# Eight output buffers and a store distance of seven units in the second part of a two-layer convolution kernel

**Trace summary.** One profiled execution on the slowest core, in us unless ns is written; L12 is line 12 of the kernel. 1 busy time (PEld: TensorE's weight loads), 2 busy tenths in 40 slices (PEclk: granted clock), 3 DMA queues, 4 the chain that ended last, 5 costly groups with the idle time before them and its releaser, 6 DMA issues.

```text
span 626.4 us, 8065 instructions; the slowest of 8 cores (618.5 to 626.4 us)
## 1 busy us (share of the span) xinstructions
PE 535.6 (85%) x2914; PEld 238.3 (38%) x2914; DVE 502.9 (80%) x583; ACT 410.2 (65%) x453; POOL 131.9 (21%) x69
## 2 busy tenths in 40 slices
PE   0029799999899999999999996879989798889896
PEld 0013234434344434334344442335444344444443
DVE  3687999889999799998799853688768676777684
ACT  0035767878777878786879773876676666676760
POOL 1026333434333434343434300000000000000000
PEclk9999999999999999999999999779999999999999
DMA  8983999999999999966474649999999999999987
GB/s 229 310 247 82 301 261 260 256 247 240 256 261 237 273 286 264 252 163 177 119 192 112 181 128 218 259 276 333 305 332 304 311 320 296 327 330 304 326 293 239
DMA packets 113132, 158.32 MB, mean 253 GB/s; under 512 B 7373, under 2 KB 86093, under 8 KB 113093
## 3 DMA queue, kind: packets, MB, share of 16 engines
q1 hardware_dynamic: 104160, 124.26, 75.1%
q10 hardware_dynamic: 8933, 33.56, 14.0%
HBM read 77.90 MB, written 67.11 MB: 231 GB/s over the span
## 4 chain that ended last, share of the span: by engine, by line
PE 45%; DMA 30%; DVE 9%; SPq 7%; ACT 4%; issue 4%; POOL 1%; DVEq 0%; ACTq 0%; POOLq 0%
PE acc L401 32%; DMA x<-y 22%; PE acc L417 8%; SPq L292 4%; DMA x<-in_xb 3%; PE acc L482 3%; DVE halves L762 3%; DMA sides<-halves 3%; DVE yst L851 2%; SPq L253 2%; DVE xbn L683 2%; ACT halves L596 2%; DMA y<-yst 2%; ACT x L601 1%; DVE yst L775 1%
## 5 line engine op out<-in xcount | busy, mean ns | idle before, releaser
L401 PE MATMUL acc<-halves,weights 128*128 128x512 f16 x1152 | 264.3, 385 | 8.9 <-DVE weights L755 5.6
L482 PE MATMUL acc<-x,sign 128*128 128x512 f16 x584 | 179.9, 391 | 27.5 <-ACT x L622 20.5
L401 PEld LDWEIGHTS acc<-halves,weights 128*128 128x128 f16 x1152 | 109.3, 99 | 158.4 <-issue 29.2
L834 DVE TENSOR_TENSOR x<-halves,x 128x2048 f16<-128x2048 f32 (+2 forms) x39 | 84.1, 2157 | 52.9 <-ACT x L601 46.7
L596 ACT ACTIVATE halves<-x,shift_n,gain_y 128x2048 f32<-128x2048 f32 (+1 forms) x35 | 72.4, 2069 | 62.0 <-DMA x<-y 62.0
L762 DVE SCALAR_TENSOR_TENSOR halves<-x,gain,halves 128x1040 f16<-128x1040 f32 x64 | 96.2, 1503 | 20.2 <-ACT halves L526 20.1
L366 POOL TENSOR_TENSOR mixed<-x 128x1040 f32<-128x1040 f32 x32 | 65.6, 2049 | 142.3 <-DVE halves L762 127.0
L683 DVE BATCH_NORM_STATS2 xbn<-x 128x6 f32<-128x508 f32 (+1 forms) x128 | 79.1, 667 | 15.5 <-DMA x<-in_xb 15.3
L775 DVE SCALAR_TENSOR_TENSOR yst<-acc,unscale,half 128x1024 f32<-128x1024 f32 x64 | 81.7, 1276 | 11.3 <-issue 6.0
L482 PEld LDWEIGHTS acc<-x,sign 128*128 128x128 f16 x584 | 53.5, 99 | 82.0 <-ACT x L622 27.3
L534 ACT ACTIVATE half<-acc,level,unscale 128x1024 f32<-128x1024 f32 x32 | 38.5, 1204 | 67.9 <-PE acc L401 34.8
(11 more groups left out here) (83 smaller groups left out, 351.4 us busy)
## 6 DMA issues: line engine op xcount, KB each, us to landing
x<-y SPq DMA_DIRECT2D x73, 512.0 KB, 24.4
y<-yst SPq DMA_DIRECT2D x32, 1024.0 KB, 8.3
x<-in_xb SPq DMA_DIRECT2D x56, 520.0 KB, 7.0
y<-yst ACTq DMA_DIRECT2D x26, 896.0 KB, 11.8
sides<-halves SPq DMA_DIRECT2D x192, 65.0 KB, 4.9
y<-mixed ACTq DMA_DIRECT2D x9, 896.0 KB, 12.5
x<-in_xb SPq DMA_DIRECT2D x8, 585.0 KB, 7.6
bandf<-in_band SPq DMA_DIRECT2D x8, 384.0 KB, 6.2
```

Source lines behind the costliest of these rows:

```text
L401: mm = nc.tensor.matmul(sums(part)[:, a:a + 4, :], wt[k % 2][:, w:w + P], part_rows(src[r])[:, a:a + 4, j:j + J_OUT], start=starts and j = ...
L482: mm = nc.tensor.matmul(out, wt, src[:, c0 + tap - 1:c1 + tap - 1, 1:1 + J_OUT], start=first, stop=last)
L834: nc.vector.tensor_tensor(dst[:, ws, 1, cs, 1:1 + J_OUT], src, dst[:, ws, 0, cs, 1:1 + J_OUT], ALU.subtract).then_inc(ready, 1)
```

**Starting point.**

- time, median of 3: 628.91 us
- profiled execution, its time: 628.22 us
- its span, slowest core (core 7): 626.4 us
- spans of the 8 cores: 618.5 to 626.4 us
- TensorE, VectorE, ScalarE, GpSimd busy: 85%, 80%, 65%, 21%
- first pass of the second part (L608): at 391.79 us
- last sum ends, last stores issued: 620.6 us, 620.7 us

**Task.**

```python
x = x + _L0_conv_ref(_gn(x), L0_conv_w)                     # depthwise 13x13, reflect padding
x = x + _L1_conv_ref(_gn(x), L1_conv_weight, L1_conv_bias)  # dense 8x8 channels, 3x3, edge padding, signs x mean |w|

def _gn(v, G=4, eps=1e-5):   # mean and variance of 2 channels x 1024 x 1024
    ...
    return ((g - m) / jnp.sqrt(s + eps)).reshape(v.shape)
```

**Modification.** The output buffers become eight: five are slices of tensors that are free once the first part has been computed (`mixed`, `halves`, `sides`, the two half tiles, the weights), and three are those of `yst`. The pairs of half tiles and of weight buffers are each allocated as one tensor for this. Store u - 7 follows the split of unit u, where store u - 4 did. Sum u waits for store u - 8; sums 0 to 4 wait for no store, and sums 5 to 7 for the tile store that last used their buffer.

```diff
+HELD = 7
-        half = [sb(f"half{s}", [P, PY]) for s in range(2)]
+        halves_y = sb("halves_y", [P, 2 * PY])
+        half = [halves_y[:, s * PY:(s + 1) * PY] for s in range(2)]
...
-        weights = [sb(f"weights{s}", [P, 2 * NW], F16) for s in range(2)]
+        both_weights = sb("both_weights", [P, 4 * NW], F16)
+        weights = [both_weights[:, s * 2 * NW:(s + 1) * 2 * NW] for s in range(2)]
...
-        yout = [yst[:, s * UC:(s + 1) * UC] for s in range(3)] + [mixed[:, 0:UC]]
+        yout = [mixed[:, 0:UC], halves[:, 4 * UC:6 * UC].bitcast(F32), sides[:, 0:2 * UC].bitcast(F32),
+                halves_y[:, 0:UC], both_weights[:, 0:2 * UC].bitcast(F32)]
+        FREE_OUT = len(yout)
+        yout += [yst[:, s * UC:(s + 1) * UC] for s in range(Y_TILES)]
+        NO = len(yout)
...
         def unit_stored(u):
-            twice = (u % 4 == 0) + (u == UNITS - 1)
-            return stored[u % 4], 16 * (u // 4 + 1 + twice)
+            twice = (u % NO == 0) + (u == UNITS - 1)
+            return stored[u % NO], 16 * (u // NO + 1 + twice)
...
             for u in range(2, UNITS):
                 split_unit(u)
                 borders(u - 1)
-                if u >= 4:
-                    store_unit(u - 4)
+                if u >= HELD:
+                    store_unit(u - HELD)
             borders(UNITS - 1)
-            for u in range(UNITS - 4, UNITS):
+            for u in range(UNITS - HELD, UNITS):
                 store_unit(u)
...
-            for n in range(CHUNKS - Y_TILES, CHUNKS):
-
-                dve.wait_ge(*tile_stored(n))
             for u in range(UNITS):
                 if u + 2 < UNITS:
                     u_low_half(u + 2)
                 dve.wait_ge(u_conv_done, u + 1)
-                if u >= 4:
-                    dve.wait_ge(*unit_stored(u - 4))
+                if u >= NO:
+                    dve.wait_ge(*unit_stored(u - NO))
+                elif u >= FREE_OUT:
+
+                    dve.wait_ge(*tile_stored(CHUNKS - 1 - (CHUNKS - 1 - (u - FREE_OUT)) % Y_TILES))
```

More of the change, by code:

```diff
@@ L118, in build @@
         bandf = sb("bandf", [P, NB])
-        weights = [sb(f"weights{s}", [P, 2 * NW], F16) for s in range(2)]
+        both_weights = sb("both_weights", [P, 4 * NW], F16)
+        weights = [both_weights[:, s * 2 * NW:(s + 1) * 2 * NW] for s in range(2)]
         whi = [w[:, 0:NW] for w in weights]
         wlo = [w[:, NW:] for w in weights]
-        both = [w[:].rearrange("p (h n) -> p h n", h=2) for w in weights]
+        both = [w.rearrange("p (h n) -> p h n", h=2) for w in weights]
         ctr = sb("ctr", [P, 2 * P])
@@ L127, in build @@
         w0_first, w0_rest = [t.rearrange("p (c k) -> p c k", k=K0 * K0) for t in (
-            half[0][:, 0:GROUP_CH * K0 * K0], yst[:, 0:(NCH - GROUP_CH) * K0 * K0])]
+            halves_y[:, 0:GROUP_CH * K0 * K0], yst[:, 0:(NCH - GROUP_CH) * K0 * K0])]
         xbn = sb("xbn", [P, (2 * NBN + 1) * 6])
@@ L192, in build @@
         added = [sem(f"added{s}") for s in range(UN)]
-        stored = [sem(f"stored{s}") for s in range(4)]
+        stored = [sem(f"stored{s}") for s in range(NO)]
         def part_rows(t):
@@ L215, in half_rows @@
         def half_rows(n):
-            return half[n % 2][:].rearrange("p (a j) -> p a j", j=J_OUT)
+            return half[n % 2].rearrange("p (a j) -> p a j", j=J_OUT)
         def sums(part):
@@ L349, in _ @@
                 load_unit(u)
-            for s in range(4):
-                sp.wait_ge(*unit_stored(UNITS - 4 + (s - UNITS) % 4))
+            for u in range(UNITS - NO, UNITS):
+                sp.wait_ge(*unit_stored(u))
         @block.gpsimd
@@ L627, in store_unit @@
                 act.wait_ge(*unit_added(u))
-                out, q = yout[u % 4], 2 * STEP * u + 1
+                out, q = yout[u % NO], 2 * STEP * u + 1
                 if u == 0:
@@ L635, in store_unit @@
                     act.dma_start(y2[q:q + 2 * STEP, :, :].rearrange("(w r) c e -> (r c) w e", w=2),
-                                 out[C:P - C, :].rearrange("p (w e) -> p w e", w=2)).then_inc(stored[u % 4], 16)
+                                 out[C:P - C, :].rearrange("p (w e) -> p w e", w=2)).then_inc(stored[u % NO], 16)
                 else:
@@ L641, in store_unit @@
                         act.dma_start(y2[q:H, :, cols].rearrange("r c e -> (r c) e"),
-                                     out[C:P, cols]).then_inc(stored[u % 4], 16)
+                                     out[C:P, cols]).then_inc(stored[u % NO], 16)
             act.wait_ge(vr_ready, 1)
@@ L851, in add_banks @@
                 nc.vector.scalar_tensor_tensor(
-                    out=yout[u % 4][:, cols], in0=acc[:, bank + b0:bank + b1, :].rearrange("p b e -> p (b e)"),
+                    out=yout[u % NO][:, cols], in0=acc[:, bank + b0:bank + b1, :].rearrange("p b e -> p (b e)"),
                     scalar=oscale[:], in1=yin[u % UN][:, cols], op0=ALU.mult, op1=ALU.add).then_inc(added[u % UN], 1)
```

**Forecast.** The DMA engines were taken to bound the second part; loads landing about 5 us earlier, with the final stores level with the last sum, gave 628.9 - 5 = 623.9 us, range 618.5 to 629.5 us.

**After the run.** The kernel now needs 0.61% more time.

The changed kernel takes 633.63 us, the median of 6 runs (632.01 to 633.97), against 629.0 us (627.97 to 631.09) for the kernel before. The ratio is 1.0061, with a 95% interval of 1.0041 to 1.0081: it is slower by 0.6%, some 4 us. Forecast were 623.9 us. The ratios in this document are those on record with their intervals; they differ by up to 0.13% from the quotients of the medians (here 1.0074). Executions in which the cores of a die ran at a lower granted clock are left out of all medians and ratios: one of ten of one experiment (661.49 us) and four of 23 of the kernel before on one chip (674.57 to 686.85 us).

A forecast was written before the change was run, and what follows sets the result against it.

The forecast's parts named there:

- What bounds the second part: Second part, steady stretch: DMA engines are the limit, share about 1; ScalarE waits 62.0 us for loads of 25 to 30 us.
- The freed first sums buy little: Start of second part: sums 0 to 4 lose a 6.1 us stall, gaining little because unit 4 still lands at 410.8 us.
- the lead is 5 us: Second part: unit 8 lands about 5 us earlier, and later loads and the last sum keep this.
- the 8.7 us of the stores held back: Second part: three units' stores, 2.75 MB at 316 GB/s, move behind the last load; not all of that time is gained.
- Seven stores (6.4 MB) then drain from about 597 us: End of second part: stores take some 21 us at 300 GB/s, about level with the last sum and its store.
- half-empty tail: From 600 us, last loads in: DMA share 0.71, 7 to 8 us unused, to take three units' stores.
- The strongest other side: End: last load still at 602 us, seven stores drain at 230 GB/s in 28 us; 632.5 us; slower overall had chance 0.11.

**Why the prediction was wrong.**

**The main cause.** The changed kernel is 0.6% slower because it holds the first stores back. That leaves the loads alone on the DMA engines, and there, at a full share, they move less. In the changed kernel the first store begins at 433.3 us instead of 416.4 us, and between 405 and 435 us the median core moves 249.5 GB/s instead of 307.5 GB/s. The bytes of the second part are the same, and from 405 us to the last load the DMA engines have no idle time in either kernel, so what is not moved early is moved later: 58 GB/s over 30 us are 1.7 MB, or 5.5 us at the later 318 GB/s. With eight buffers and a distance of four units between a split and the store issued behind it, throughout, the kernel took 0.9996 of the time before (0.9976 to 1.0015); with a distance of seven only at the start, and four at the end, 1.0074 (1.0048 to 1.0101), as much as the change itself (1.0061). With four at the start and seven at the end it took 1.0014 (0.9989 to 1.0038), so the end alone costs nothing that stands clear of the noise. Pairs of kernels with the same end and a distance of seven or four at the start put the cost at 2.2 us (631.05 against 628.82 us), 3 us (ratios 1.0061 and 1.0014) and 4.8 us (629.42 against 624.61 us); the last pair also holds the catching up, three stores issued early in between, during which the kernel with seven moves as much as the other (324.5 against 323 GB/s from 435 to 595 us). What in the loads keeps them at 240 GB/s when alone was not tried.

**What bounds the second part: right.** The prediction named the DMA engines, with TensorE fed by loads of 25 to 30 us. In the chain of waits after the change a load takes 29.4 us, for 29.8 us before, and from 435 to 595 us the median core moves 320.5 GB/s against 319 before.

**The freed first sums buy little: right.** VectorE's 6.1 us wait for the last tile stores of the first part went, and with it TensorE's gap and the fall of its granted clock to 0.50. The kernel with eight buffers, freed first sums and the old distance is at 0.9996.

**Loads alone are slower, so the lead is 5 us and not the 8.7 us of the stores held back: right in kind, somewhat high in size.** In the mean of the eight cores the last load comes 3.8 us earlier (595.1 against 598.9 us) and the last sum 4.3 us earlier (612.6 against 616.9 us). The signs were in the profile of before: 217 and 230 GB/s at a share of 1.

**"Seven stores (6.4 MB) then drain from about 597 us, some 21 us at 300 GB/s, about level with the last sum and its store": this step failed.** The drain took 31.2 us in the mean of the cores, from 595.1 to 626.3 us, and ended 13.7 us behind the last sum. Its bytes were too few and its rate too high. First, a distance of seven is not seven stores outstanding: with the last load in, the units issued but not yet landed count too, and those not yet summed. 8.15 MB were stored behind the last load, against 5.37 MB before. Second, these bytes moved at 326 GB/s while the engines were busy (8.15 MB in 25.0 us), but 6.2 us of idle time came on top, so the mean was 261 GB/s and not 300. Against the kernel before, the 2.78 MB more are 8.5 us at 326 GB/s, and that is the whole difference of the two drains, 31.2 and 22.6 us. So the drain was 8.6 us longer and the lead only 3.8 us, which makes the end 4.8 us later: 626.3 instead of 621.5 us. The prediction counted on the idle time of the end to take up what the lead of 5 us left of the 8.7 us of stores, and that did not happen. Even with all 6.2 us filled, the end would have come at 620.1 us in the mean of the cores (an estimate: 595.1 and 25.0 us), 1.4 us and not 5 us earlier than before.

**The "half-empty tail" was not filled.** The prediction put three stores into the 7 to 8 us of unused DMA time behind the last load. Behind the last load 6.2 us were idle before and 6.2 us after. The held-back stores were ready, but ScalarE's program issues one a unit until its last split is done, with about one in flight and the engines at a share of 0.66 from 600 to 605 us; and a new, nearly idle stretch came at the very end, a share of 0.23 over the last 7 us. With the three issued as the last loads land, and all else as in the changed kernel, the idle time fell from 6.2 to 4.6 us and the ratio from 1.0061 to 1.0010 (0.9991 to 1.0028). Why the end runs out so unevenly was not tried.

**The strongest other side was half the right one.** It had seven stores behind a last load without any lead, and the stores alone at 230 GB/s: 632.5 us. That is near the 633.63 us measured, but by luck: there was a lead of 3.8 us, more was stored than seven stores, and stores alone ran at 336 GB/s with the queue full; the 230 GB/s of before was a tail in which too few stores were in flight (share 0.66). It was the loads that were slow alone.

**The range** (618.5 to 629.5 us) rested on the drain being level with the last sum. A balance of engine time would have shown the danger: with the engines full from 405 us to the last load, the end is the engine time of all bytes plus the idle time behind that load. Engine time (the time of all load and store packets divided by 16) after 405 us rose from 209.6 to 215.4 us, by 3.7 us in the loads and 2.1 us in the stores, and the idle time behind the last load stayed at 6.2 us. Those 5.8 us, less 1.1 us by which packets overlap more than before, are the 4.8 us at the end but for rounding. Some 0.6 us of the rise is 0.19 MB more after 405 us, as the second part began 0.7 us later in the changed kernel's profiled execution (391.5 against 390.8 us); whether the change does that is open.

**What to carry to other kernels.**

Where the DMA engines are full, putting stores off moves no work away: it can pay only by the idle engine time that it fills, so name that idle time and check that the stores can be issued into it. Read GB/s beside the share, for here a share of 1 with loads alone moved a quarter less than the mixture (240 against 318 GB/s). And count a backlog in bytes behind the last load, with what is in flight, not by the distance in the program.

**What the runs showed of the hardware.**

- Loads alone, 4 KB packets of half-megabyte transfers from `y1`, kept all 16 engines busy at some 240 GB/s, 276 ns a packet (415 to 425 us). With stores beside them load packets took 198 ns early (415 to 425 us) and 241 ns in the steady stretch, where store packets took 161 ns. Stores alone with a full queue moved 336 GB/s. What in the loads sets their 240 GB/s was not tried.
- The Trainium skill, "HBM Reference", section "Specifications", gives about 358 GB/s for a core whose neighbour streams too. The loads alone stay well below it here, at 237 to 249 GB/s on core 4, so this limit does not account for the slow stretch. A single 5 us stretch of the mixture reached 398 GB/s on that core, above it, while core 5 moved 216 GB/s.
- With loads and stores both under way the two queues got about even shares: in the kernel before, core 7 moved 160 GB/s of loads and 166 GB/s of stores between 425 and 435 us. The Trainium skill, "DMA: Bandwidth & Descriptors", section "Queues, rings and completion order", says that each engine goes round the queues that have work for it, packet by packet; the even shares fit that, but they do not prove it, for the program stores about as much as it loads.
- In the changed kernel issuing a store took ScalarE's queue 0.32 to 0.36 us in the steady stretch and 1.7 to 1.8 us in the burst at the end (608.37 to 612.00 us), the last two 4.47 us together. The burst held up its issuing engine, which had nothing else to do there. The first store, issued while the loads had the engines alone, took 3.30 us (429.01 us on core 4), for about 0.6 us in the kernel before; why was not tried.
